# A graph layer on one core: wider windows of destination nodes, x's statistics earlier, one key in five on ScalarE

**Profile.** How to read it: one execution, slowest core, us unless ns; L and a number is a source line. 1 busy time by engine, 2 the same in 40 slices (tenths; PEclk the granted TensorE clock), 3 DMA queues, 4 the chain that set the end, 5 groups by cost and what they waited for, 6 DMA issues and landing times.

```text
span 1634.2 us, 37845 instructions
## 1 busy us (share of the span) xinstructions
PE 1477.7 (90%) x15270; PEld 901.0 (55%) x15270; DVE 1110.2 (68%) x1683; ACT 716.9 (44%) x927; POOL 410.6 (25%) x228
## 2 busy tenths in 40 slices
PE   2978889779999999899999989999999998599898
PEld 2756656334465565555455555545565565355565
DVE  6589964596688898644588867568898874555200
ACT  4340011322478788712276771228778782321000
POOL 2030020074021121361011126131221226485100
PEclk9965569779999999999999999999999998799999
DMA  4000030411000000020000001300000001401000
GB/s 120 1 1 1 1 70 1 150 46 60 1 2 2 2 2 2 2 77 33 1 2 3 2 2 52 89 14 21 2 2 2 2 3 52 114 26 52 13 25 25
DMA packets 11666, 44.21 MB, mean 27 GB/s; under 512 B 3577, under 2 KB 3937, under 8 KB 8324
## 3 DMA queue, kind: packets, MB, share of 16 engines
q1 hardware_dynamic: 10203, 39.47, 8.1%
q10 hardware_dynamic: 1308, 2.56, 0.6%
HBM read 34.35 MB, written 7.68 MB: 26 GB/s over the span
## 4 chain that ended last, share of the span: by engine, by line
PE 70%; DVE 15%; issue 8%; ACT 5%; DMA 1%; POOL 1%; DVEq 1%; SPq 0%; ACTq 0%; POOLq 0%
PE PS L701 17%; PE PS L734 8%; PE PS L808 7%; PE PS L825 7%; PE PS L716 5%; PE PS L747 4%; PE PS L884 4%; PE PS L685 4%; DVE arena L1444 3%; DVE arena L1321 3%; PE PS L888 3%; PE PS L886 3%; ACT arena L1094 2%; PE PS L810 2%; PE PS L661 2%
## 5 line engine op out<-in xcount | busy, mean ns | idle before, releaser
L701 PE MATMUL PS<-arena 128*128 128x512 f16 (+1 forms) x1728 | 314.9, 344 | 24.1 <-DVE arena L1411 11.5
L1444 DVE TENSOR_REDUCE arena<-PS 128x2 f32<-128x1024 f32 (+7 forms) x316 | 313.0, 997 | 32.9 <-PE PS L825 25.5
L1085 ACT ACTIVATE arena<-PS 128x1024 f32<-128x1024 f32 (+4 forms) x324 | 266.7, 823 | 113.1 <-PE PS L810 82.5
L551 POOL TENSOR_TENSOR arena<-arena 128x708 f16<-128x708 f32 (+9 forms) x81 | 136.4, 1684 | 677.3 <-ACT arena L1094 677.3
L1434 DVE TENSOR_TENSOR arena<-arena 128x708 f16<-128x708 f32 (+7 forms) x243 | 239.6, 986 | 61.6 <-ACT arena L1094 58.8
L1094 ACT ACTIVATE arena<-arena 128x1024 f16<-128x1024 f32 (+4 forms) x324 | 275.4, 851 | 0.0
L701 PEld LDWEIGHTS PS<-arena 128*128 x1728 | 170.1, 99 | 168.4 <-issue 33.8
L884 PEld LDWEIGHTS PS<-arena 128*128 128x128 f16 (+1 forms) x2040 | 183.3, 97 | 122.0 <-issue 90.5
L884 PE MATMUL PS<-arena 128*128 128x65 f16 (+1 forms) x2040 | 220.6, 195 | 24.9 <-DVE arena L1479 13.8
L808 PE MATMUL PS<-arena 64*128 64x354 f16 (+8 forms) x1944 | 218.4, 330 | 2.3 <-ACT arena L1102 2.1
L886 PE MATMUL PS<-arena 128*128 128x64 f16 (+1 forms) x2040 | 218.2, 192 | 0.0
(11 more groups left out here) (199 smaller groups left out, 1598.7 us busy)
## 6 DMA issues: line engine op xcount, KB each, us to landing
x_spill<-arena SPq DMA_DIRECT2D x2, 2240.0 KB
arena<-x_spill SPq DMA_DIRECT2D x2, 2240.0 KB
arena<-in_tm_w SPq DMA_DIRECT2D x4, 1024.0 KB, 4.9
arena<-in_up_w SPq DMA_DIRECT2D x4, 1024.0 KB, 4.8
arena<-in_dn_w SPq DMA_DIRECT2D x4, 1024.0 KB, 5.0
arena<-in_sp_w SPq DMA_DIRECT2D x3, 1024.0 KB, 5.0
arena<-in_cr_w SPq DMA_DIRECT2D x3, 1024.0 KB, 4.8
out<-arena SPq DMA_DIRECT2D x10, 250.0 KB
```

The source lines that it names most:

```text
L701: last = mm_(PS[:, b * ACC + s:b * ACC + e], w[:, k, ds(m * 128, 128)], v[:, k, s:e], start=(k == 0 and i == 0), stop=(k == KD - 1 and i = ...
L1085: a_(e32[u % 3][0:rows_, :, 0:e - s], PS[0:rows_, at:at + 1024].rearrange("p (h c) -> p h c", h=2)[:, :, 0:e - s], ACT.Exp).then_inc(S["ex ...
L1444: v.tensor_reduce(part_max[g % 2][0:rows_, :, t - CHUNKS[c][0], r], PS[0:rows_, at0:at0 + 1024].rearrange("p (h c) -> p h c", h=2)[:, :, 0 ...
```

**Starting point.**

| | before |
|---|---|
| median of 3 runs | 1636.82 us |
| the profiled execution | 1636.29 us |
| its span | 1634.2 us |
| TensorE busy | 1477.7 us (90%) |
| VectorE busy | 1110.2 us (68%) |
| ScalarE busy | 716.9 us (44%) |
| GpSimd busy | 410.6 us (25%) |
| matmuls of the key loop (line 685) | 660, 114.6 us busy, 21.5 us idle before them |
| keys (line 1321) | 330, 105.4 us busy |
| windows added (line 1314) | 110, 34.5 us busy |

**Task.**

```python
x = x + _L0_gnn_ref(_layernorm(x), edge_index, edge_attr_3, lin_w, lin_b, conf_w, conf_b)
...
    row, col = (edge_index[0], edge_index[1])
    edge_weight = jax.nn.sigmoid(edge_attr @ conf_w.T + conf_b)[:, 0]
    deg = jnp.zeros((x.shape[0],), dtype=x.dtype).at[row].add(1.0)
    deg_inv_sqrt = jnp.where(deg > 0, jax.lax.rsqrt(deg_safe), 0.0)
    norm = deg_inv_sqrt[row] * deg_inv_sqrt[col] * edge_weight
    out = jnp.zeros_like(x).at[col].add(x[row] * norm[:, None])
    return out @ lin_w.T + lin_b
```

**Change tried.** Groups have five chunks and 23 destinations in place of three and 15, so there are 66 groups of 230 columns and not 110 of 150. From chunk 60 on, the second chunk of each group gets its key from ScalarE: the distance of each column from the key's place by Abs, then for each half of the weight Relu of weight minus weight times distance. The weights' high half is now the weight times 1 - 2^-11, so rounded. VectorE makes the remaining keys without a wait for each one's place in the ring; what keeps the order is the wait ahead of each added window. Ahead of the loop VectorE takes x's statistics before the edges' logits (which need the edge attributes and the confidence weights) and before most one-hots, and TensorE turns two tiles of x before it counts the first two parts of the sources.

```diff
-GC = 3
+GC = 5
-WIN = 15
+WIN = 23
+ACT_AT = 1
+ACT_FROM = 12
...
+        def by_act(c):
+            return c % GC == ACT_AT and c >= GC * ACT_FROM
...
@@ block.tensor
-            pe.wait_ge(hi_ready, 1)
...
+            x_turn(0)
+            x_turn(1)
+            pe.wait_ge(hi_ready, 1)
             degrees(0)
             degrees(1)
-            x_turn(0)
-            x_turn(1)
             pe.wait_ge(w_split, 1)
             for t in range(NT):
                 y_product(t)
                 if t + 2 < NT:
                     x_turn(t + 2)
+                if t + 2 < HOT_PARTS and t < 3:
                     degrees(t + 2)
+                if 4 <= t < HOT_PARTS - 1:
+                    degrees(t + 1)
...
-                    pe.wait_ge(key_made, e0 + (c + 1))
+                    pe.wait_ge(act_key_made if by_act(c) else key_made, e0 + (c + 1))
...
@@ block.scalar
-            act.wait_ge(logit_ready, 1)
-            a_(ew, ew, ACT.Sigmoid, bias=confw[:, 3:4]).then_inc(ew_ready, 1)
...
+                if t == 5:
+                    act.wait_ge(logit_ready, 1)
+                    a_(ew, ew, ACT.Sigmoid, bias=confw[:, 3:4]).then_inc(ew_ready, 1)
...
+            act.wait_ge(table_ready, 1)
+            act.wait_ge(w_parts, 1)
+            edges = act.value_load(passes[0:1, 0:1], min_val=EC, max_val=EC * ((N - 1) // WIN + 1))
+            with act.Fori(0, edges, EC) as e0:
+                act.wait_ge(moved, e0 + 1)
+                seen = 0
+                for c in range(EC):
+                    if by_act(c):
+                        g, i = c // GC, (c // GC) % 2
+                        key = key_halves[:, c % RING, :, :]
+                        act.wait_ge(hot_free, e0 + (c + 1))
+                        a_(distance[i], iota[:, :], ACT.Abs, scale=-1.0, bias=krel[:, c:c + 1]).then_inc(distances, c + 1 - seen)
+                        seen = c + 1
+                        act.wait_ge(distances, e0 + seen)
+                        a_(key[:, :, 1], distance[i], ACT.Relu, scale=w_neg[:, 0, g:g + 1], bias=w_act[:, 0, g:g + 1])
+                        a_(key[:, :, 0], distance[i], ACT.Relu, scale=w_neg[:, 1, g:g + 1],
+                           bias=w_act[:, 1, g:g + 1]).then_inc(act_key_made, 5 if c >= GC * (ACT_FROM + 1) else c + 1)
...
@@ block.vector
             x_statistics(0)
+            bounds()
+            x_scales(0)
+            half_hots()
+            source_hots(v, 1)
+            x_low(0)
+            x_statistics(1)
+            x_low(1)
+            x_scales(1)
+            source_hots(v, 2)
+            x_low(2)
+            source_hots(v, 3)
             base_table()
-            x_scales(0)
-            source_hots(v, 2)
-            x_statistics(1)
-            x_low(0)
-            x_scales(1)
-            x_low(1)
-            source_hots(v, 3)
-            for t in range(2, NT):
+            x_low(3)
+            logits()
+            source_hots(v, 4)
...
+            for t in range(4, NT):
                 x_low(t)
-                if t + 2 < NT:
-                    source_hots(v, t + 2)
-                if t == 4:
...
+                if t + 1 < HOT_PARTS:
+                    source_hots(v, t + 1)
+                if t == 7:
+                    weights()
...
             dve.wait_ge(table_ready, 1)
+            dve.wait_ge(hot_free, RING)
...
                     for c in range(GC * g, GC * (g + 1)):
-                        dve.wait_ge(hot_free, e0 + (c + 1))
+                        if by_act(c):
+                            continue
                         v.tensor_scalar(key_both[:, c % RING, :], iota[:, :], krel[:, c:c + 1], w_both[:, c:c + 1],
-                                        ALU.is_equal, ALU.mult).then_inc(key_made, 1)
+                                        ALU.is_equal, ALU.mult).then_inc(key_made, 2 if by_act(c - 1) else 1)
```

More of the change, by code:

```diff
@@ L114, in build @@
         hi_hot = view(EA + 7920, F16, EC, NT, parts=TP)
[L115 to L122, removed]
+        key_halves = view(EA + 14520, F16, RING, KW, 2, parts=TP)
+        key_both = view(EA + 14520, F32, RING, KW, parts=TP)
+        w_act = view(R1 + 53760, F32, 2, NG, parts=TP)
+        w_neg = view(R1 + 59456, F32, 2, NG, parts=TP)
+        distance = [view(R1 + 59984 + 512 * i, F16, KW, parts=TP) for i in range(2)]
+        lo_twice = view(EA + 14520, F16, EC, 2, parts=TP)
+        hi_twice = view(EA + 15840, F16, EC, 2, parts=TP)
+        base_keys = view(EA + 17160, F32, NG, parts=TP)
+        spans = view(EA + 17424, F32, NG, parts=1)
         xs = view(WSL + UNIT, F32, NT, D, parts=TP)
@@ L178, in build @@
         zero_col = sb("zero_col", [TP, 1], F32)
+        bases_f = sb("bases_f", [1, NG], F32)[:, :]
+        bases_i = sb("bases_i", [1, NG], I32)[:, :]
         widest = sb("widest", [1, 2], F32)
@@ L240, in build @@
         key_made, hot_free, added, moved, adj_done = (sem(s) for s in ("key_made", "hot_free", "added", "moved", "adj_done"))
+        act_key_made, distances, w_parts = (sem(s) for s in ("act_key_made", "distances", "w_parts"))
         part_high, part_low = sem("part_high"), sem("part_low")
@@ L1020, in _ @@
                 a_(y_halves[:, t, 0, :], y_scaled[t % 2], ACT.Copy).then_inc(y_high, 1)
+            act.wait_ge(table_ready, 1)
[15 more added lines that the diff above has]
+                           bias=w_act[:, 1, g:g + 1]).then_inc(act_key_made, 5 if c >= GC * (ACT_FROM + 1) else c + 1)
+                act.sem_inc(act_key_made, EC - seen)
+                act.sem_inc(distances, EC - seen)
             act.wait_ge(adj_done, 1)
@@ L1186, in _, with bounds, half_hots, logits @@
             source_hots(v, 0)
[L1187 to L1199, removed]
+            def bounds():
+                dve.wait_ge(dstg_in, 16)
+                v.tensor_reduce(dmm[:, 0:1], dst_g, AX.X, ALU.min)
+                v.tensor_reduce(dmm[:, 1:2], dst_g, AX.X, ALU.max).then_inc(bounds_ready, 1)
+            def half_hots():
+                pairs_ = [TP, EC, NT // 2, 2]
+                v.tensor_tensor(hi_hot.rearrange("p c (a b) -> p c a b", b=2), hi_twice.unsqueeze(2).broadcast_to(pairs_),
+                                iota[:, 0:NT].rearrange("p (a b) -> p a b", b=2).unsqueeze(1).broadcast_to(pairs_),
+                                ALU.is_equal).then_inc(hi_ready, 1)
+            def logits():
+                dve.wait_ge(attr_in, 16)
+                dve.wait_ge(conf_in, 16)
+                link(v.tensor_scalar(ew, attr[:, 0, :], confw[:, 0:1], None, ALU.mult))
+                link(v.scalar_tensor_tensor(ew, attr[:, 1, :], confw[:, 1:2], ew, ALU.mult, ALU.add))
+                v.scalar_tensor_tensor(ew, attr[:, 2, :], confw[:, 2:3], ew, ALU.mult, ALU.add).then_inc(logit_ready, 1)
             def base_table():
@@ L1283, in _, with weights @@
             x_statistics(0)
-            base_table()
-            x_scales(0)
-            source_hots(v, 2)
-            x_statistics(1)
-            x_low(0)
-            x_scales(1)
-            x_low(1)
-            source_hots(v, 3)
-            for t in range(2, NT):
-                x_low(t)
-                if t + 2 < NT:
-                    source_hots(v, t + 2)
-                if t == 4:
[L1297 to L1300, removed]
+            bounds()
[9 more added lines that the diff above has]
+            source_hots(v, 3)
+            base_table()
+            x_low(3)
+            logits()
+            source_hots(v, 4)
+            def weights():
+                dve.wait_ge(ew_ready, 1)
+                link(v.tensor_scalar(ew, ew, 0.0, ES, ALU.max, ALU.mult))
+                link(v.tensor_scalar(w_halves[:, :, 1], ew, 1.0 - 2.0 ** -11, None, ALU.mult))
+                link(v.tensor_tensor(w_halves[:, :, 0], ew, w_halves[:, :, 1], ALU.subtract))
+                for i in range(2):
+                    v.tensor_copy(w_act[:, i, :], w_halves[:, ACT_AT::GC, 1 - i])
+                    last = v.tensor_scalar(w_neg[:, i, :], w_halves[:, ACT_AT::GC, 1 - i], -1.0, None, ALU.mult)
+                last.then_inc(w_parts, 1)
+            for t in range(4, NT):
+                x_low(t)
+                if t + 1 < HOT_PARTS:
+                    source_hots(v, t + 1)
+                if t == 7:
+                    weights()
             dve.wait_ge(adj_zeroed, ZERO_DVE + 1)
             dve.wait_ge(table_ready, 1)
+            dve.wait_ge(hot_free, RING)
             dve.sem_inc(added, 1)
@@ L1326, in _ @@
                 dve.wait_ge(key_made, e0 + EC)
+                dve.wait_ge(distances, e0 + EC)
                 v.tensor_scalar(krel, krel, float(KW), None, ALU.subtract).then_inc(moved, EC // 3)
```

**Estimate beforehand.** In the key loop TensorE was to limit at half clock and VectorE at full. An earlier y start of 10 to 12 us, an unchanged 137 us loop and 1 to 2 us behind it gave 12 us less: 1624.5 us, range 1615 to 1633.

**After the run.** The edit saved 1.8% of the run time.

The kernel takes 1607.06 us (median of 4 runs, 1606.1 to 1608.42) against 1636.35 us of the kernel before (4 runs, 1635.45 to 1637.35): a ratio of 0.9821, 95% interval 0.9804 to 0.9838. It is 29.3 us faster, where 12 were forecast, and lies under the range of 1615 to 1633.

A forecast was written before the change was run, and what follows sets the result against it.

The forecast's parts named there:

- Ahead of the loop: Before the key loop: x's statistics start when x lands, at 14 to 17 us, and y starts 10 to 12 us earlier.
- A key's price on VectorE: In the key loop: a key rises from about 0.27 us to 0.35 with 80 more columns at about 1 ns each.
- The step: Key loop pricing: 80 more columns at about 1 ns each make a key 0.35 us and an added window 0.43.
- An added window and its waits: In the key loop: an added window with its waits rises from 0.35 us to 0.43.
- The clock: In the key loop: TensorE limits at granted clock 0.50 with 2.04 us a group; filling it raises the clock, then VectorE's 1.83 limits.
- the forecast swing: In the key loop: the loop swings between TensorE's limit at half clock and VectorE's at full, about 1.93 us a group.
- The sum: Whole kernel: 12 us less in all, 1624.5 us, with the key loop at 137 us as before.
- forecast loop of 137 us: Key loop: 12 groups of 2.2 us, 6 us lost to GpSimd's y halves, 54 groups of about 1.93; 137 before too.
- The loss to GpSimd's y halves: In the key loop: 6 us lost to GpSimd's y halves.
- ScalarE hides its passes: In the key loop: ScalarE's three passes for a key stay under 0.63 us each and hide.
- The rival to slower: Key loop: half-clock matmul grows from 0.19 us pitch with its columns; loop 190 us, kernel about 1677. Chance of slower 0.08.

**Why the prediction was wrong.**

The direction was right and the size was not: 12 us less were forecast, and 29.3 were measured. The main cause of the gain is the key loop, 23.6 of the 29.9 us by which the span fell, and the forecast had given it nothing, because it priced both of VectorE's instructions there, the key and the added window, too high. Within the loop ScalarE's keys are the larger part: with them taken back alone the kernel took 1625.45 us against 1607.06, and the loop 128.8 us against 112.2. The rest, 135.7 to 128.9 us, comes with the groups of five.

**Ahead of the loop: right mechanism, mis-sized.** The forecast had x's statistics start at 14 to 17 us and y 10 to 12 us earlier. x landed at 17.9 us, and the count of the first two parts of the sources, put at 4 us, took 7.2 (66 matmuls, at 0.109 us each; in the kernel before they had taken 7.2 as well, in time that was idle). Later in the same trace 33 such matmuls take 2.04 us, 0.062 each, and at that price the 66 would have taken 4.1. y and the loop started 7.4 us earlier. With the new order alone the kernel took 1630.71 us against 1635.65, so 4.9 us less.

**A key's price on VectorE: mis-sized.** The step took 80 more columns at 1 ns each, worked out from the added window, and made a key 0.35 us. The window reads PSUM and SBUF, and for it the step is right: its fastest one went from 299 to 379 ns. The keys read and write SBUF with one source: their fastest went from 342 to 380 ns, half a nanosecond a column, and one starts 0.31 us after the other, where it had been 0.27. The durations (shortest, median, longest, in ns) of keys and windows, first in the kernel before, then in the one after:

```profile
L1321 DVE TENSOR_SCALAR arena<-iota,arena x330: 342/351/1255, 85.0 to 223.6; 125x150 f32<-125x150 f16 x165
L1314 DVE SCALAR_TENSOR_TENSOR arena<-PS,arena x110: 299/314/316, 89.2 to 224.8; 125x150 f32 x110
...
L1375 DVE TENSOR_SCALAR arena<-iota,arena x276: 380/412/1354, 79.6 to 192.6; 125x230 f32<-125x230 f16 x138
L1367 DVE SCALAR_TENSOR_TENSOR arena<-PS,arena x66: 379/408/437, 82.7 to 193.8; 125x230 f32 x66
```

The Trainium skill says in VectorE: DVE Perf Modes, Mode 2×_2P and Why PSUM operands drop a tier, that an operation with a single source in SBUF can give two results a cycle and that a float32 operand in PSUM holds it to one. By this rule the keys' slope is half the window's, and the traces agree, 38 ns against 80 for the same 80 columns. The added window has a second source as well, and no run here separates that from its operand in PSUM.

**An added window and its waits: mis-sized.** The step took 0.35 us for it from the groups of three and added 0.08. The 0.08 was right. But some 0.12 of the 0.35 were no cost of the window: they came from VectorE's waits for a place in the ring ahead of each key, and they show only in short groups: taken out of groups of three they gave 14.5 us (1630.71 to 1616.24), put back into the kernel after they cost nothing that can be measured (1607.67 against 1607.06). The forecast had no term for these waits, which the change takes out, and gave no reason. In groups of five the time from a window to the next key is 0.30 us with or without them: the remaining 0.22 and the 0.08. The cause lies in VectorE's sequencer, which hands the instructions on to the engine: in groups of three with the waits it finished its work for a window 0.05 us before the window started, group after group, and in groups of five with full matmuls 0.6 us or more before. Both errors together make the 1.83 us forecast for a group with a ScalarE key into 1.54, and the 2.2 of a group without one into 1.85.

**The clock: the mechanism half right, its course wrong.** TensorE does fill up at the granted clock of 0.50, and then the clock rises. But it rose once, between 104 and 106 us, after the groups had asked for 10 weight loads at 0.19 us each in 1.85 us, and it stayed at 1.00; the forecast swing, with 1.93 us a group on average, did not come in this kernel. Nor did the 2.04 us that the forecast gave TensorE for a group at 0.50 hold: those loads took 1.85 to 1.9. At 1.00 TensorE needs 1.12 us of loads in 1.54 and limits nothing. At 0.50 it would need some 1.85 (estimated from 14 loads in 2.6 us between 101.5 and 104), so without the rise up to 0.3 us in each of 54 groups was at stake; no run here holds the clock down in the full kernel. With every second matmul of the full kernel cut from 230 to 70 columns, so 150 on average, the clock stayed at 0.50 for the 8 us in which the groups still took 1.85 us, though GpSimd's work had ended; so it is the wide matmuls that bring it back in groups of that length. In the shorter groups it did swing, between 0.50 and 1.00, and the time was the same, 1605.88 us.

**The sum.** Of the forecast loop of 137 us, 54 groups were put 0.39 us too high and 12 groups 0.35, about 25 us together. Against that stand three terms. The loss to GpSimd's y halves, put at 6 us, was 8.5: the three groups that it held up took 14.0 us, where three others take 5.55. Ahead of the loop 3.6 us too many were forecast. Behind it 1 to 2 us were to be gained, and 1.1 were lost: the matrix product did not begin at a higher clock. The clock had been 1.00 in the loop, but TensorE then stood idle for 4.3 us and the product began at 0.50, as in the kernel before. It was 6.1 us until the clock was back, 5.0 in the kernel before. All traces of this case go this way: the rest behind the product's first matmul took 1403.4 to 1403.7 us where the clock came back after some 3 us, 1405.1 to 1405.4 after some 5, and 1406.2 to 1406.5 after some 6. The 25 us less these three terms make some 16 to 17, and 17.3 is what the forecast of the whole was short of.

**ScalarE hides its passes: right, but barely.** The three passes for a key were to stay under 0.63 us each. They take 0.49, 0.65 and 0.62 us, and ScalarE is busy for 9.8 of 10 us in the loop. It has the time for this one key in five and for no more.

**The rival to slower,** a matmul growing from a pitch of 0.19 us in proportion to its columns to 0.29, did not happen: at the clock of 0.50 the 230 columns were loaded every 0.19 us, where 150 had gone every 0.137 us.

**What each part is worth depends on the others.** Groups of five gave 6.8 us of the loop where the waits stood (135.7 to 128.9), but cost 8.6 where they were gone (120.2 to 128.8). Wider keys and fewer windows about cancel, and most of what the larger group brought was hiding the waits. Why groups of three without waits should not do better with a key on ScalarE is open: it was not tried. ScalarE's three passes for a key took 1.5 us at 230 columns, more than the 1.02 us of such a group.

**What to carry to other kernels.**

Price a wider instruction by the slope of its own kind, taken from two sizes of it in the trace, and not by that of a neighbour with another operand in PSUM. Where the busiest engine shows short gaps between instructions that wait for nothing late, count what its sequencer has to do between them (waits, register loads), and look in the trace how long before the instruction the sequencer was done: a lead that stays at its smallest, here 0.05 us, means that the sequencer sets the pace. Taking such waits out, or putting more work between them, can be worth more than a faster instruction, but not both at once. A vector engine that is the limit is best relieved of whole instructions: a mask of equality is also the positive part of one minus a distance, which ScalarE can make.

**What the runs showed of the hardware.**

A wait that holds nothing up can still have a price. Ahead of each of 330 keys VectorE waited for TensorE to be done with the chunk ten before, which TensorE had finished about two groups earlier. In groups of three keys these waits cost 14.5 us, as VectorE's sequencer had no lead; in groups of five with full matmuls, where its lead was 0.6 us or more, they cost nothing that can be measured. The Trainium skill says in VectorE: DVE Perf Modes, The DRAIN you can't avoid, that eight copies took as long with a semaphore after each as with one after the last. No run here takes such signals away, as every key keeps its own; what was taken out is the wait ahead of a key.

While GpSimd subtracts the y halves, a key on VectorE takes up to 1.26 us at 150 columns, where it otherwise takes 0.34 to 0.36, and up to 1.35 us at 230 columns, where it otherwise takes 0.38 to 0.44. So the wider key makes more columns in about the same slot.

In three of the seven traces with the new order ahead of the loop, among them that of the kernel after without ScalarE's keys, the granted clock fell to 0.50 for a few microseconds between 51 and 57 us, in the middle of the products of y. A stretch of 10 us shows it as a mean of 0.83. This stretch and the twelve matmuls of one product, first in the kernel after, then in the one without ScalarE's keys:

```profile
50.00:60.00 10.00, 10.00 (x92) 7.78 (x92) 5.07 (x4) 4.78 (x8) 0.00 (x0) 1.00 0.01 2
...
51.12 2.78 PE L668 MATMUL PS<-arena 128*125 128x512 f16 x12
```

```profile
50.00:60.00 10.00, 9.91 (x70) 7.03 (x70) 5.29 (x5) 2.93 (x6) 0.00 (x0) 0.83 0.01 2
...
52.03 4.47 PE L668 MATMUL PS<-arena 128*125 128x512 f16 x12
```

The loop of these three kernels began 2.3 to 3 us later. In the one shown, 1.7 us of its 2.6 are these twelve matmuls; the first twelve, from 34 us on, had already taken 1.0 us longer (5.05 us against 4.08). Nothing in the code ahead of that point differs from a kernel whose clock stayed at 1.00. TensorE had waited 0.75 us for one-hots just before, but in the kernel after it had waited 0.70 us there and its clock stayed. What made it fall no run here shows.
